# Staging the attention features and the last network of a four-layer kernel by token halves

### What does this kernel compute?

```python
def _L3_xattn_ref(encoder_hc, decoder_hq, w_sim, b_sim, W_qv, b_qv):
    w1, w2, w3 = (w_sim[:d], w_sim[d:2 * d], w_sim[2 * d:])
    Sim = (encoder_hc @ w1)[:, :, None] + (decoder_hq @ w2)[:, None, :] + jnp.einsum('bid,bjd->bij', encoder_hc * w3, decoder_hq) + b_sim[0]
    A = jax.nn.softmax(Sim, axis=2)
    hq_hat = jnp.einsum('bij,bjd->bid', A, decoder_hq)
    Batt = jax.nn.softmax(jnp.max(Sim, axis=2), axis=1)
    hc_bar = jnp.einsum('bi,bid->bd', Batt, encoder_hc)[:, None, :]
    hc_hat = jnp.broadcast_to(hc_bar, encoder_hc.shape)
    feats = jnp.concatenate([encoder_hc, hq_hat, encoder_hc * hq_hat, encoder_hc * hc_hat], axis=-1)
    return feats @ W_qv + b_qv

def _L3_ffn_ref(tgt, ...):      # expert 0 alone has weight 1
    h = jax.nn.relu(tgt @ w1[0] + b1[0])          # 128 -> 512
    x = tgt + h @ w2[0] + b2[0]                   # 512 -> 128
    return (x - mean) * jax.lax.rsqrt(var + LN_EPS) * gamma + beta

    x = x + _L3_xattn_ref(_layernorm(x, axis=-1), ctx_1024, ...)
    x = x + _L3_ffn_ref(_layernorm(x, axis=-1), ...)
```

### What does the change do?

- The sums and norms that end the third network alternate: sum 0, statistics 0, sum 1, apply 0, statistics 1, apply 1.
- The queries, their scores, the maxima, the exponentials and the probabilities pass in halves with a signal for each half. The maxima are reduced with their sign turned.
- The row term is multiplied with a wide, mostly zero left operand straight into row layout (8 x 128), and the negated maxima are added in the same PSUM group by a product with the identity; the prepared operand is made on GpSimd.
- The row `b_qv` is added to `x` by GpSimd instead of VectorE.
- The probabilities and the context rows are copied from PSUM by ScalarE instead of VectorE; the weighted context mean is read from PSUM without a copy.
- All four features of a half are summed in one bank, feature by feature, and added to `x` once.
- The last network turns token half 0, multiplies its hidden products, and turns half 1 after them; the low parts of its input are made from PSUM, without the copy to `xnT`.
- Its second output half goes to two banks in pairs of batches, each pair is normed by itself, and the store has three parts instead of two.
- The numbers of filler products (`keep_busy`) differ.

```diff
--- before.py
+++ after.py
@@ -235,7 +235,7 @@
-        hc_bar = sb("hc_bar", [D, NB])
+        own_wide = scratch[:, 8, 0:NB * NB].rearrange("p (b c) -> p b c", b=NB)
...
@@ -401,7 +401,7 @@
         x3_exp = sem("x3_exp")
-        x3_own = sem("x3_own")
+        x3_pv_copied = sem("x3_pv_copied")
         x3_prob = sem("x3_prob")
...
@@ -452,7 +452,7 @@
-                return (0, 0) if self.E == 1 and not self.gated else (1, 0)
+                return (1, 0)
...
@@ -661,12 +661,11 @@
             load_weights(w3_in, ffn3, 0)
-            for half in range(2):
+            for part in (slice(0, 4), slice(4, 6), slice(6, 8)):
                 sp.wait_ge(result_ready, 1)
...
-                four = slice(4 * half, 4 * half + 4)
-                sp.dma_start(out[:, four, :], x[:, four, :]).then_inc(store_done, 16)
-            sp.wait_ge(store_done, 32)
+                sp.dma_start(out[:, part, :], x[:, part, :]).then_inc(store_done, 16)
+            sp.wait_ge(store_done, 48)
...
@@ -946,34 +945,30 @@
             mixed(ffn2)
+            pool.memset(scratch[:, 8, 0:NB * NB], 0.0).then_inc(st.sem, st.one())
+            pool.wait_ge(st.sem, st.n)
+            pool.tensor_scalar(scratch[:, 8, 0:NB * NB:NB + 1], ones[:, 0:NB], col("w1s"), -1.0, ALU.mult, ALU.mult)\
+                .then_inc(st.sem, st.one())
+            pool.wait_ge(st.sem, st.n)
+            pool.sem_inc(consts_pe, 1)
+            st.close()
             inverse_roots()
             split_weights(ffn3, 0)
+            pool.wait_ge(rows_wanted, 1)
...
+            pool.tensor_tensor(x[:, :, :], x[:, :, :], row_b("bqv"), ALU.add).then_inc(rows_added, 1)
             inverse_roots()
-            inverse_roots()
+            inverse_roots((0,))
+            for pair in (slice(4, 6), slice(6, 8)):
+                pool.wait_ge(var_ready, 1)
...
+                pool.tensor_tensor(rstd[:, pair], var_eps[:, pair], neg_half[:, pair], ALU.pow)\
+                    .then_inc(rstd_ready, 1)
...
-            def evacuate_transposed(dst, also=(), split=False, at=0):
...
-                for half in range(2):
-                    act.wait_ge(transposed, 1)
...
-                    tokens = slice(half * 512, (half + 1) * 512)
-                    act.activation(dst[:, tokens], bank[at + half][:, :], ACT.Copy).then_inc(st.sem, st.one())
-                    if split:
-                        act.activation(in_hi[:, 0, tokens], bank[at + half][:, :], ACT.Copy)\
-                            .then_inc(st.sem, st.one())
-                        act.wait_ge(st.sem, st.n)
-                        act.sem_inc(input_hi_ready, 1)
-                act.wait_ge(st.sem, st.n)
-                act.sem_inc(feat_ready, 1)
-                for token in also:
-                    act.sem_inc(token, 1)
-                st.close()
...
@@ -1124,13 +1119,20 @@
-            def ffn(f, enter=True, begun=False):
-                tokens_in = enter_halves(f, begun) if enter else None
+            def round_tokens(half):
...
+                act.wait_ge(transposed, 1)
...
+                act.activation(in_hi[:, 0, half * 512:(half + 1) * 512], bank[ffn3.entry_bank(half)][:, :], ACT.Copy)\
+                    .then_inc(input_hi_ready, 1)
...
+            def ffn(f, begun=False):
+                tokens_in = enter_halves(f, begun) if f.gated else round_tokens
...
                     for fc in range(f.FC):
-                        if tokens_in and (n, fc) == f.second_half_at():
+                        if (n, fc) == f.second_half_at():
                             tokens_in(1)
...
@@ -1261,25 +1263,31 @@
             mixed(ffn2)
-            evacuate_transposed(xnT, also=[feat_ready_dve])
             act.activation(gap_exp[:, :], gap[:, :], ACT.Exp).then_inc(st.sem, st.one())
+            for half in range(2):
+                act.wait_ge(transposed, 1)
...
+                act.activation(xnT[:, half * 512:(half + 1) * 512], bank[half][:, :], ACT.Copy)\
+                    .then_inc(feat_ready_dve, 1)
+            st.close()
...
             for g in range(2):
-                act.wait_ge(x3_neg, 1)
...
+                act.wait_ge(x3_neg, g + 1)
                 for i in range(4):
...
                                    bias=neg_max[:, g, i:i + 1], accum_out=z[:, 0, b:b + 1])\
-                        .then_inc(st.sem, st.one())
-                act.wait_ge(st.sem, st.n)
-                act.sem_inc(x3_exp, 1)
+                        .then_inc(x3_exp, 1)
             act.wait_ge(x3_arg, 1)
...
             act.activation(batt2[:, :], batt[:, :], ACT.Exp, bias=bstat[:, 0:1],
-                           accum_out=bstat[:, 1:2]).then_inc(st.sem, st.one())
-            act.wait_ge(st.sem, st.n)
-            act.sem_inc(x3_bexp, 1)
+                           accum_out=bstat[:, 1:2]).then_inc(x3_bexp, 1)
+            for g in range(2):
+                act.wait_ge(x3_t, g + 1)
+                act.activation(probT[:, 0, 4 * g:4 * g + 4, :], b4(4 + g), ACT.Copy).then_inc(x3_te, 1)
+            for g in range(2):
+                act.wait_ge(x3_pv, g + 1)
+                act.activation(kT[:, g * 512:(g + 1) * 512], bank[6 + g][:, :], ACT.Copy).then_inc(x3_pv_copied, 1)
+            round_tokens(0)
             ffn(ffn3)
...
@@ -1614,23 +1622,26 @@
                         tokens = slice(t * P, (t + 1) * P)
+                        pair = not f.gated and half == 1
+                        at = f.output_bank(half) + (1 if pair and t >= 2 else 0)
                         for fc in range(f.FC):
-                            m = mm(b4(f.output_bank(half))[:, t, :], hT[:, half, fc, tokens], f.w2(0, fc),
+                            m = mm(b4(at)[:, t, :], hT[:, half, fc, tokens], f.w2(0, fc),
                                    start=(fc == 0), stop=(fc == f.FC - 1))
-                    m.then_inc(y_done, 1)
+                        if t == 3 or pair and t == 1:
+                            m.then_inc(y_done, 1)
...
                 if not f.gated:
-                    for half in range(2):
-                        transpose_half(half, source, f.entry_bank(half))
+                    transpose_half(0, source, f.entry_bank(0))
+                    keep_busy(7, 6)
                 hidden(0)
-                if f.gated:
-                    transpose_half(1, source, f.entry_bank(1))
+                transpose_half(1, source, f.entry_bank(1))
                 output(0)
                 hidden(1)
-                pe.wait_ge(feat_ready, 2)
...
+                if f.gated:
+                    pe.wait_ge(feat_ready, 2)
...
@@ -1852,66 +1863,65 @@
             transpose_half(0, xn, 0)
-            keep_busy(5, 2)
+            keep_busy(5, 4)
             transpose_half(1, xn, 1)
-            keep_busy(5, 6)
-            pe.wait_ge(feat_ready, 1)
...
-            pe.wait_ge(x3_sim, 1)
...
+            keep_busy(5, 4)
+            for g in range(2):
+                pe.wait_ge(x3_sim, g + 1)
+                for b in range(4 * g, 4 * g + 4):
+                    m = mm(b4(g)[:, b % 4, :], qT[:, b * P:(b + 1) * P], ctxT[:, b * P:(b + 1) * P])
+                m.then_inc(x3_sims, 1)
+            pe.wait_ge(consts_pe, 1)
...
+            row_sims = bank[3][0:NB, 0:P]
             for b in range(NB):
-                m = mm(b4(b // 4)[:, b % 4, :], qT[:, b * P:(b + 1) * P], ctxT[:, b * P:(b + 1) * P])
-                if b % 4 == 3:
-                    m.then_inc(x3_sims, 1)
-            for b in range(NB):
-                m = mm(bank[2][:, b:b + 1], xnT[:, b * P:(b + 1) * P], col("w1s"))
-            m.then_inc(x3_own, 1)
-            pe.wait_ge(ctx_tok_loaded, 16)
-            for g in range(2):
-                keep_busy(6, 2)
-                pe.wait_ge(x3_prob, 1)
...
+                mm(row_sims, own_wide[:, b, :], xnT[:, b * P:(b + 1) * P], start=(b == 0), stop=False)
+            pe.wait_ge(x3_neg, 2)
+            mm(row_sims, neg_max8[:, 0, :], ident[:, :], start=False, stop=True).then_inc(x3_row_turned, 1)
...
+            feats = (xnT, kT, normed[:, 0, :], normed[:, 1, :])
...
+            def project_feature(g, i):
...
+                for b in range(4 * g, 4 * g + 4):
+                    m = mm(b4(g)[:, b % 4, :], feats[i][:, b * P:(b + 1) * P], w("wqv", i * D, D),
+                           start=(i == 0 and b % 4 == 0), stop=(i == 3 and b % 4 == 3))
+                return m
...
+            def turn_probabilities(g):
+                pe.wait_ge(x3_prob, g + 1)
                 for i in range(4):
...
                 t.then_inc(x3_t, 1)
-            pe.wait_ge(x3_row, 1)
...
-            pe.transpose(bank[3][0:NB, 0:P], m_sim[:, :], ident[:, :]).then_inc(x3_row_turned, 1)
...
-            def project_features(banks, features):
...
-                for b in range(NB):
-                    t = slice(b * P, (b + 1) * P)
-                    for i in features:
-                        m = mm(b4(banks + b // 4)[:, b % 4, :], feats[i][:, t], w("wqv", i * D, D),
```

(180 more changed lines are left out.)

46 lines of the change are left out of this document (11 added, 35 removed).

### What does the profiler show before the change?

The page is one execution under the profiler, slowest core; times in us unless marked ns, Lnnn a source line. Parts: engine busy times, 40 slices in busy tenths (PEclk is TensorE's granted clock), DMA queues, the critical chain, the costliest instruction groups (busy, mean ns, idle before and its releaser), DMA issues. The chain is left out here.

```text
span 800.2 us, 14748 instructions
## 1 busy us (share of the span) xinstructions
PE 734.6 (92%) x5110; PEld 595.6 (74%) x5110; DVE 524.6 (66%) x1387; ACT 459.1 (57%) x1388; POOL 417.0 (52%) x410
## 2 busy tenths in 40 slices
PE   6988899999899999888889999899889999998985
PEld 3656796776688887776787888666678888887875
DVE  5996476676666666575856777668765556666564
ACT  3992456665777776563245777389734466663221
POOL 6854346774676653533224676466431488874011
PEclk9999999999999999999999999989999999999879
DMA  7002122210000000000004444000020232200000
GB/s 284 2 1 83 64 101 87 91 68 0 2 1 2 8 1 1 1 2 1 18 24 131 148 136 162 2 1 2 3 65 17 95 103 87 85 14 0 1 1 27
DMA packets 16217, 38.47 MB, mean 48 GB/s; under 512 B 1880, under 2 KB 6000, under 8 KB 15888
## 3 DMA queue, kind: packets, MB, share of 16 engines
q1 hardware_dynamic: 16144, 37.53, 13.9%
HBM read 36.87 MB, written 0.66 MB: 47 GB/s over the span
## 5 line engine op out<-in xcount | busy, mean ns | idle before, releaser
L1289 PE MATMUL banks<-input_hi,weights_in_lo 128*128 128x512 f32 x296 | 121.3, 410 | 6.0 <-PEq L1654 4.4
L1289 PE MATMUL banks<-input_lo,weights_in_hi 128*128 128x512 f32 x296 | 116.9, 395 | 0.0
L1289 PE MATMUL banks<-input_hi,weights_in_hi 128*128 128x512 f32 x296 | 116.6, 394 | 0.0
L1016 ACT ACTIVATE probabilities<-banks,neg_max 128x128 f32<-128x128 f32 x256 | 91.3, 473 | 12.0 <-DVE neg_max L2024 12.0
L713 POOL TENSOR_TENSOR rstd<-var_eps,neg_half 128x4 f32<-128x4 f32 x24 | 24.8, 1035 | 124.5 <-POOLq L712 105.8
L824 POOL TENSOR_TENSOR hidden_lo<-hidden,hidden_hi 128x512 fp32r<-128x512 f32 x50 | 64.7, 1297 | 42.2 <-ACT hidden L1171 39.8
L1016 ACT ACTIVATION_READ_ACCUMULATOR probabilities<-banks,neg_max 128x1 f32 x256 | 73.6, 313 | 0.0
L831 POOL TENSOR_TENSOR hidden<-hidden,scratch 128x512 f32<-128x512 f32 x48 | 62.2, 1295 | 19.2 <-ACT hidden L1157 16.7
L1289 PEld LDWEIGHTS banks<-input_hi,weights_in_lo 128*128 128x128 f32 x296 | 56.4, 190 | 20.4 <-issue 6.0
L781 POOL TENSOR_TENSOR weights_in_lo<-weights_in,weights_in_hi 128x256 fp32r<-128x256 f32 (+2 forms) x33 | 42.7, 1293 | 53.5 <-ACT weights_in_hi L1182 52.5
L1289 PE MATMUL banks<-hidden_hi,weights_out_lo 128*128 128x512 f32 x164 | 67.6, 412 | 1.2 <-POOL weights_out_lo L814 1.2
(11 more groups left out here) (288 smaller groups left out, 1839.6 us busy)
## 6 DMA issues: line engine op xcount, KB each, us to landing
scratch<-cw_rows SPq DMA_DIRECT2D x25, 512.0 KB, 3.7
weights_out<-w_in SPq DMA_DIRECT2D x17, 256.0 KB, 2.7
weights_in<-w_in SPq DMA_DIRECT2D x8, 512.0 KB, 3.6
weights_in<-w_in SPq DMA_DIRECT2D x9, 256.0 KB, 2.6
weights_in<-w_in SPq DMA_DIRECT2D x16, 128.0 KB, 2.2
weights_out<-w_in SPq DMA_DIRECT2D x16, 128.0 KB, 2.1
wq<-w_in SPq DMA_DIRECT2D x1, 1024.0 KB, 5.0
wo<-w_in SPq DMA_DIRECT2D x1, 1024.0 KB, 7.2
```

Of the source, the lines that this page charges most:

```text
L1016: act.activation(prob[:, n // 2 % 2, h, :], b8(n % (2 if prune else 3))[:, i, :], ACT.Exp, bias=neg_max8[:, n % 4, i:i + 1], accum_out=z[: ...
L1289: return pe.matmul(o, l, rh, start=start, stop=stop, **kw)
```

### How fast was the old version?

| | us |
|---|---|
| median of 3 runs (lowest to highest) | 800.36 (798.9 to 802.33) |
| the profiled execution's own time | 801.9 |
| its span, first to last instruction | 800.2 |
| mean granted TensorE clock | 0.974 |
| TensorE matmul busy | 734.6 (92% of the span) |
| VectorE busy | 524.6 (66%) |
| ScalarE busy | 459.1 (57%) |
| GpSimd busy | 417.0 (52%) |

### Faster or slower?

The kernel now needs 1.1% less time.

| | before | changed |
|---|---|---|
| median, us | 800.35 (798.9 to 802.33) | 791.4 (790.05 to 792.55) |
| ratio to before, 95% interval | | 0.9885 (0.9844 to 0.9925) |
| span of the profiled execution | 800.2 | 790.4 |
| mean granted clock | 0.974 | 0.981 |

The account below looks back on a forecast made before the run. The prediction took a chain of short steps between VectorE, TensorE and ScalarE in the last 67 us as the bound, no engine full. 6.3 - 0.9 + 1.7 + 0.2 = 7.3 us gained, so 793.1 us, between 790.0 and 797.0.

Parts of the forecast that it names:

- the earlier start of the network: Ahead of the last network: it needs only the first token half, so starts near 768 us instead of 774.25; 6.3 us gained.
- turning the second half: In the last network: the second half's transposes stand between its first hidden products and its first output; 0.9 us lost.
- the end: After the last product: two batches done earlier and a pair left, about 1.7 us less; smaller last store, guessed 0.2 us.
- the network's clock: TensorE's clock, 0.50 when the last network began: lower-clock cost kept, so no gain counted; without it some 2.5 us more gained.
- first normed half: Ahead of the last network: first half of the normalised tokens at about 764.8 us, following the new order with old durations.
- possible extra: Last network: some 2.5 us more gained if TensorE's lower clock does not remain; left out of the sum.
- a short idle stretch: TensorE ahead of the last network: the new order leaves one too, so the lower clock's cost was kept.
- the row sum on GpSimd: Ahead of the last network: adding a row to x, 1.22 us on VectorE, goes to GpSimd; listed as freeing VectorE.
- the copies on ScalarE: Ahead of the last network: copies of probabilities and context rows (the latter 1.29 us for both halves) leave VectorE for ScalarE.
- 4.2 us of work for four batches: After the last product: sum and norm of four batches; half goes, 0.5 us comes for the other pair's last pass.

### Why was the prediction right, and where its sizes were off?

The change was forecast to give 793.1 us, 7.3 us less; the measured median is 791.4 us, 9.0 us less, inside the range. The changed stage itself, from the first norm statistics after the third network to the end, went from 67.2 to 57.0 us in the profiles. In the terms of the forecast, the traces show 5.9 us for the earlier start of the network (forecast 6.3), a loss of 0.1 for turning the second half (0.9), 1.9 for the end (1.9) and 2.5 for the network's clock (nothing). That is 10.2 us in the traces, 9.0 us by the medians. The direction and the main term were right, and the sum stayed in the range though a term of 2.5 us was missing.

**The main cause.** Most of the gain is a shorter chain ahead of the last network, and 2.5 us of it is TensorE's clock in that network. The chain consists of short steps between engines. From the second half of the probabilities to the first normed half of the tokens it took 21.2 us before and 13.9 us after: 7.25 of the 10.2 us. The work now passes in token halves there, and each half goes on as soon as it is ready. Making features two to four wait for the operands of both halves made the stage 2.0 us longer, 0.6 us of it a fall of the clock and 1.3 us the wait. Turning both token halves ahead of the network again made it 1.35 us longer. Behind the features, from their last product to the first normed half, the traces show 3.7 us before and 2.2 after: before, VectorE took the statistics of the second half ahead of norming the first. This last piece has no run of its own.

**TensorE's clock, left out of the sum.** The prediction kept the lower clock for the network's first products and named 2.5 us as a possible extra. That extra came: from the network's first product to the first of its second token half it took 10.1 us before and 7.7 after. With the changed kernel's filler products ahead of the network (matmuls whose result nobody reads) taken away, the clock was back at 0.50, those first products took 2.4 us longer, and the stage was 1.7 us longer. With fillers added to the kernel before and nothing else changed, its stage was 2.3 us shorter. The step that failed was the guess that a short idle stretch would be left ahead of the network and would keep the clock down: the diff's fillers cover nearly all of it (0.36 us is left, where before three stretches of 1.27, 0.75 and 0.55 us stood). Nor does one short stretch always do it: with both halves turned first, TensorE was idle for 1.45 us ahead of the network, and the clock stayed at 1.00. The Trainium skill ("TensorE: Matmul & The Clock Gate", section "What's actually happening") says that the throttled clock is the default and activity releases it. These two runs agree: the network's first 12 products took 5.5 us at 0.50, which is the lower level of 1.2 GHz, and 3.0 us at 1.00, the upper of 2.4 GHz.

**The earlier start, 6.3 us forecast, 5.9 measured.** The first normed half came where the order of the steps put it: 31.8 us into the stage, forecast (764.8 us in the time of the kernel before) and measured. That is closer than the working can claim, since it names no loss at the start and the stretch had one of 0.9 us; part of this agreement is luck. Then the 16 filler products held up its turning by 1.0 us. Inside the stretch there was also a loss that the prediction didn't see: the alternating norms left TensorE idle for 2.98 us, its clock fell to 0.50 for the scores, and the maxima came 0.9 us later than before. Two things worked there. With more fillers in TensorE's idle stretch and the alternation kept, the clock stayed at 1.00, the maxima came 1.56 us earlier and the stage was 1.6 us shorter: that is the clock. Two kernels whose clock was at 1.00 throughout that stretch, one with the alternation and one with the norm order of before, had their maxima 1.59 us apart: that is the order. With the alternation VectorE stood idle for 1.40 us while GpSimd made the inverse roots of the second half; in the order of before it norms the first half meanwhile. The old norm order alone, with the clock still at 0.50 while the second half was turned, made the stage 1.9 us shorter.

**The transposes of the second half, 0.9 us forecast as a loss, about 0.1 us measured.** TensorE waits for the last ReLU there anyway. From the end of the first products to the first output product it took 1.1 us before and 1.2 after. Starting on the first half alone was worth 1.35 us when it was undone by itself.

**The end by pairs, 1.9 us forecast, 1.9 in the comparison of the two traces** (1.6 to the last result, 0.3 for the store). Undone by itself it was worth 1.4 us, so the pairs were sized 0.5 us too large, and luck filled it: about 0.4 us at the end came from shorter waits of VectorE around its sum, which the kernel with the four batches together kept. (The forecast's 4.2 us of work for four batches is 4.4 us by the rows; half of it less 0.5 us is the 1.7 us that was used.)

**Moves between engines, counted as gains and worth nothing.** The prediction listed the row sum on GpSimd and the copies on ScalarE among what frees VectorE. With the row sum back on VectorE the stage was 56.9 us, with the four copies back, also 56.9 us, against 57.0. VectorE had idle stretches of that size in both places. With the row term in its old form and the copies in their old place behind it, the stage was 0.5 us longer, at an unchanged clock. So the step that failed was to take VectorE's busy time in front of a wait for a part of the chain. The time forecast for the first normed half was right in spite of it; the forecast says that it was got by following the order of the steps, and doesn't show the working.

**What stays open.** The features' operands and products took 5.7 us less together. The products' share is 2.3 us, and two numbers account for it: from the last operand to the last product it took 6.57 us before, 5.74 us in the changed kernel when it waited for both halves, and 4.30 us in the changed kernel. So 1.4 us is the flow by halves (1.3 at the end of the stage), and 0.8 us is left for the lower clock of before, read from the window of 760 to 764 us below. Of the operands' 3.4 us, the row term in its old form with the copies gives 1.2 us back, of which only 0.5 us reached the end of the stage. The rest is only read from the trace of before: the second half of the probabilities was turned at a clock of 0.50 in 1.09 us, after in 0.60; the operands of both halves were made in full width ahead of any product; and VectorE waited for its own last result before each signal,

```profile
752.45 0.69 DVE L2579 COPY probabilities_keys<-banks 128x512 f32<-128x512 f32 x1 [0.26 <-DVEq L2578]
753.39 0.69 DVE L2579 COPY probabilities_keys<-banks 128x512 f32<-128x512 f32 x1 [0.26 <-DVEq L2578]
754.34 0.15 DVE L2584 RECIPROCAL row_weights_stats<-row_weights_stats 8x1 f32<-8x1 f32 x1 [0.26 <-DVEq L2583]
```

which is about 0.3 us at a time. The clock during the feature products there:

```profile
760.00:762.00 2.00, 1.99 (x9) 1.73 (x9) 1.72 (x3) 0.00 (x0) 0.00 (x0) 0.50 0.00 0
762.00:764.00 2.00, 2.00 (x17) 2.00 (x16) 0.44 (x1) 0.00 (x0) 0.00 (x0) 0.82 0.03 8
```

No run separated these.

### What carries over to other kernels?

In a chain of short steps between engines, pass the work by halves, but follow what each half leaves idle on TensorE: the alternating norms here made the first half 1.4 us earlier and the second 1.6 us later, which cost 1.6 us by the order and as much again by the clock that fell in TensorE's idle stretch. Size filler products so that they end before the data come that they wait for: 16 of them kept the clock up and still held up a transpose by 1 us, and with 11 there and 24 earlier, in the old norm order, the kernel took 788.4 us, 1.7% under the kernel before (1.4 to 2.0%), where the change alone took 791.4, 1.2% under it. Moving small operations off an engine gained nothing here where that engine waited nearby, so look for its idle time first.

### What did the hardware show that was not expected?

TensorE's clock fell while it was busy. In the kernel whose features waited for both halves, and in the one with the row term by columns and the copies on ScalarE, the last thing that TensorE had done was 16 matmuls with one column each, 1.84 and 1.99 us, with no idle stretch before them in the first and one of 0.26 us in the second. Over 756 to 758 us the clock then stood at 0.50 and 0.53. The kernel before did the same, with and without the fillers added, and this is the low clock of its feature products: with an idle stretch of 0.52 us ahead of its 16 it fell at about 759.4 us, 1.2 us behind them, among filler products that ran without a pause.

```profile
756.24 1.92 PE L1289 MATMUL banks<-row_weights,xn_tok 128*128 128x1 f32 x16 [0.52 <-PEq L1903]
758.02 3.04 PE L1289 MATMUL banks<-identity 128*128 128x128 f32 x18
```

In the changed kernel the same 16 took 1.84 us and the clock stayed at 1.00, as it did in all of its other variants. I can't say what decides between the two; that the one-column matmuls bring the fall about is not shown. It moves the time by 0.6 to 1.7 us, so a difference of that size between two variants needs a look at the clock before it is explained.

GpSimd held VectorE up. In the kernel with the old norm order, VectorE made the queries of a half (128x512) in 1.34 us while GpSimd split the weights, and the next half in 0.55 us, which it began ahead of GpSimd's next operation. First VectorE's rows, then GpSimd's:

```profile
737.32 1.34 DVE L2532 TENSOR_SCALAR queries_feat<-xn_feat,cols 128x512 f32<-128x512 f32 x1
739.62 0.55 DVE L2532 TENSOR_SCALAR queries_feat<-xn_feat,cols 128x512 f32<-128x512 f32 x1 [0.97 <-ACT xn_feat L1270]
```

```profile
737.10 1.27 POOL L780 TENSOR_TENSOR weights_in_lo<-weights_in,weights_in_hi 128x512 fp32r<-128x512 f32 x1
```

GpSimd's operation began first and ended at 738.37 us, VectorE's at 738.66. The Trainium skill ("SBUF — State Buffer", section "Who interferes with whom") calls the pair of ports that the two share an exclusive lock, held for the whole instruction by whoever starts first. The trace agrees: VectorE's operation took 0.79 us longer, and it ended 0.29 us after GpSimd's. Whether it stood still all the while isn't shown.
